# A bias laid out as 128 rows instead of broadcast by its transfer, filler moved, and a new order of a vision kernel

**Trace summary.** How to read it: one execution, slowest core, us unless ns; L and a number is a source line. 1 busy time by engine, 2 the same in 40 slices (tenths; PEclk the granted TensorE clock), 3 DMA queues, 4 the chain that set the end, 5 groups by cost and what they waited for, 6 DMA issues and landing times.

```text
span 105.7 us, 2485 instructions; the slowest of 8 cores (101.8 to 105.7 us)
## 1 busy us (share of the span) xinstructions
PE 94.4 (89%) x949; PEld 87.6 (83%) x949; DVE 70.3 (66%) x221; ACT 48.4 (46%) x118; POOL 44.1 (42%) x54
## 2 busy tenths in 40 slices
PE   5997979399988999999999999989899999999840
PEld 5996969299987999996998899979799978786620
DVE  0047485668079938459575478999999884872880
ACT  0727452456286053965736422111539646594100
POOL 4000002060877919594629924899483430000000
PEclk9999999966999999999999999999999999999996
DMA  2999999899920000000000000000000000000284
GB/s 66 188 200 249 260 323 214 227 235 264 347 84 0 3 0 6 3 0 0 0 6 0 0 0 0 0 9 0 0 0 3 6 0 0 0 6 0 58 246 151
DMA packets 4955, 8.34 MB, mean 79 GB/s; under 512 B 480, under 2 KB 4064, under 8 KB 4944
## 3 DMA queue, kind: packets, MB, share of 16 engines
q1 hardware_dynamic: 4944, 8.20, 28.5%
HBM read 6.99 MB, written 1.20 MB: 77 GB/s over the span
## 4 chain that ended last, share of the span: by engine, by line
PE 39%; DMA 20%; DVE 17%; POOL 7%; ACT 5%; issue 4%; SPq 2%; DVEq 0%; ACTq 0%; POOLq 0%
PE bank L1026 35%; DMA x_raw<-in_x 20%; PE bank L1192 3%; POOL x_lo L381 3%; POOL rstd L389 2%; DVE h L863 2%; DVE st L707 2%; DVE spec_lo L730 2%; DVE h L766 2%; POOL slot_norm L429 2%; DVE x_lo L686 1%; ACT L581 1%; SPq L346 1%; SPq L353 1%; ACT x_hi L475 1%
## 5 line engine op out<-in xcount | busy, mean ns | idle before, releaser
L1026 PE MATMUL bank<-w_tok_hi,x_hi 128*98 128x192 f32 x96 | 24.3, 268 | 4.2 <-DVE x_lo L686 2.2
L1026 PE MATMUL bank<-w_tok_lo,x_hi 128*98 128x192 f32 x96 | 23.5, 260 | 0.0
L1026 PE MATMUL bank<-w_tok_hi,x_lo 128*98 128x192 f32 x96 | 23.5, 260 | 0.0
L1026 PEld LDWEIGHTS bank<-w_tok_hi,x_hi 128*98 128x98 f32 x96 | 16.0, 172 | 5.1 <-DVE x_lo L686 2.6
L1026 PEld LDWEIGHTS bank<-w_tok_lo,x_hi 128*98 128x98 f32 x96 | 15.9, 173 | 0.0
L1026 PEld LDWEIGHTS bank<-w_tok_hi,x_lo 128*98 128x98 f32 x96 | 15.9, 173 | 0.0
L1026 PE MATMUL bank<-w_tok_hi 128*98 128x192 f32 x97 | 15.6, 277 | 0.0
L389 POOL TENSOR_TENSOR rstd<-var,neg_halves 98x2 f32<-98x2 f32 (+1 forms) x7 | 5.2, 746 | 18.5 <-issue 15.9
L1026 PE MATMUL bank<-w_p,mix 96*98 96x192 f32 (+1 forms) x64 | 11.9, 328 | 0.5 <-DVE h L766 0.5
L1026 PEld LDWEIGHTS bank<-w_tok_hi 128*98 128x98 f32 x97 | 11.2, 164 | 0.9 <-issue 0.9
L413 POOL TENSOR_TENSOR u_spec<-v_own,v_cross 98x384 f32<-98x384 f32 x8 | 8.7, 1089 | 6.5 <-DVE v_own L752 3.7
(11 more groups left out here) (113 smaller groups left out, 210.2 us busy)
## 6 DMA issues: line engine op xcount, KB each, us to landing
x_raw<-in_x SPq DMA_DIRECT2D x5, 588.0 KB, 13.3
x_raw<-in_x SPq DMA_DIRECT2D x9, 196.0 KB, 6.6
out<-h SPq DMA_DIRECT2D x8, 147.0 KB
w_tok<-in_w_tok SPq DMA_DIRECT2D x3, 192.0 KB, 5.4
pack<-in_pack SPq DMA_DIRECT2D x1, 514.0 KB, 13.9
pack<-in_pack SPq DMA_DIRECT2D x1, 428.8 KB, 15.5
w_p<-in_w_p SPq DMA_DIRECT2D x1, 192.0 KB, 13.4
pack<-in_pack SPq DMA_DIRECT2D x1, 162.0 KB, 10.8
```

The lines of the kernel that those rows point to most:

```text
L1026: return nc.tensor.matmul(dst, lhsT, rhs, start=start, stop=stop)
```

**Starting point.**

| | us |
|---|---|
| time, median of 3 runs (lowest, highest) | 107.54 (107.4, 108.06) |
| the profiled execution's own time | 107.56 |
| its span on cores 0 to 3 | 101.8, 104.3, 105.2, 105.7 |
| its span on cores 4 to 7 | 102.4, 105.5, 102.2, 105.1 |
| busy on core 3: TensorE, VectorE, ScalarE, GpSimd | 94.4, 70.3, 48.4, 44.1 |

**Computes.**

```python
def _L0_tok_ref(images, W, b):
    ...
    return jnp.einsum('bnd,de->bne', x, W) + b     # 196 tokens x 768 -> 192
...
h = _L0_tok_ref(x, L0_tok_W, L0_tok_b)
h = h + _L0_attn_ref(_layernorm(h, axis=-1), L0_attn_W_A, L0_attn_W_V, L0_attn_W_proj, L0_attn_b_proj)
h = h + _L0_ffn_ref(_layernorm(h, axis=-1), L0_ffn_slot_params, L0_ffn_scale, ...)
return h
```

**Patch.** The bias is laid out on the host as 128 equal rows, and its transfer, as large as before and at the same place in the queue, reads a row of its own for each partition. Filler: five warm-up products at first, one after the first weights have come, then two between the first and second chunk and two between the second and third. The orders of the calls of all engines change; no call of the computation is added or left out, and the count of later filler stays at 97, at other places. Four cuts of the diff: the transfer, ScalarE's list, TensorE's list, the host. GpSimd's and VectorE's lists are reordered in the same manner.

```diff
             for j in range(NCH):
                 load_chunk(1, j)
-            sp.dma_start(b_tok[:, :],
-                         tok_b.rearrange("(o e) -> o e", o=1).to_broadcast([128, DIM])).then_inc(s_btok, 16)
+            sp.dma_start(b_tok[:, :], tok_b).then_inc(s_btok, 16)
             for j in range(NCH):
                 load_chunk(2, j)
...
-            load_table(ACT.Exp, 0)
             patches_high(3)
             normed(0)
+            value_weights_high()
             patches_high(4)
-            value_weights_high()
             patches_high(5)
+            spectra_high(0)
+            normed(1)
+            normed(2)
...
+            slots_out(1)
             gelu(0)
             combine_out(0)
-            slots_out(1)
-            combine_out(1)
             y_out(0)
             gelu(1)
+            combine_out(1)
             y_out(1)
...
-            warm_up(8)
+            warm_up(5)
             pe.wait_ge(s_wtok[0], 16)
-            warm_up(2)
-            pe.wait_ge(s_xc[0][0], 16)
-            warm_up(1)
-            pe.wait_ge(s_whi, 1)
             warm_up(1)
             first_chunk(0)
+            warm_up(2)
             first_chunk(1)
+            warm_up(2)
             first_chunk(2)
             embed_chunk(1, 0)
...
             embed(3)
+            forward(0)
             embed(4)
+            forward(1)
+            values(0)
+            forward(2)
+            values(1)
             embed(5)
-            forward(0)
             embed(6)
-            forward(1)
-            forward(2)
-            values(0)
-            values(1)
+            embed(7)
             forward(3)
-            embed(7)
+            forward(4)
...
+            expert_down(1)
             expert_up(0)
-            expert_down(1)
+            keep_warm(6, before_combine=True)
             combine(0)
...
-    shared = {"tok_b": W["L0_tok_b"], **laid_out(W)}
+    shared = {"tok_b": np.broadcast_to(W["L0_tok_b"], (128, DIM)), **laid_out(W)}
```

More of the change, by code:

```diff
@@ L437, in _ @@
             rstd(0)
+            value_weights_low()
             sums(0)
             rstd(1)
-            patches_low(5)
             rstd(2)
-            value_weights_low()
-            rstd(3)
             sums(1)
             sums(2)
+            patches_low(5)
+            rstd(3)
+            slot_roots()
+            rstd(4)
             sums(3)
-            rstd(4)
+            sums(4)
             rstd(5)
-            sums(4)
-            slot_roots()
+            rstd(6)
             sums(5)
-            rstd(6)
             sums(6)
@@ L603, in _ @@
             chunk_high(2, 2)
-            load_table(ACT.Exp, 0)
             patches_high(3)
             normed(0)
+            value_weights_high()
             patches_high(4)
-            value_weights_high()
             patches_high(5)
+            spectra_high(0)
+            normed(1)
+            normed(2)
+            spectra_high(1)
+            spectra_high(2)
             patches_high(6)
             patches_high(7)
[L612 to L615, removed]
+            load_table(ACT.Exp, 0)
             normed(3)
-            spectra_high(2)
-            spectra_high(3)
-            values_out(0)
             normed(4)
             normed(5)
+            values_out(0)
+            values_out(1)
+            spectra_high(3)
             normed(6)
-            values_out(1)
+            spectra_high(4)
             values_out(2)
             values_out(3)
-            spectra_high(4)
+            normed(7)
+            spectra_high(5)
             heads_exp(0)
-            normed(7)
             soft_out(0)
-            spectra_high(5)
             spectra_high(6)
+            values_out(4)
             coefs(0)
-            values_out(4)
             spectra_high(7)
@@ L639, in _ @@
             heads_exp(1)
+            mixed_sine(1)
             soft_out(1)
-            mixed_sine(1)
             coefs(1)
@@ L647, in _ @@
             mixed_sine(6)
+            mixed_sine(7)
             unit(0)
             unit(1)
-            mixed_sine(7)
             unit(2)
+            unit(3)
             turned_units(0)
-            unit(3)
             turned_units(1)
-            unit(4)
             turned_units(2)
             turned_units(3)
+            unit(4)
             logits_out(0)
@@ L660, in _ @@
             turned_units(5)
+            dispatch_exp(0)
             turned_units(6)
             turned_units(7)
-            dispatch_exp(0)
+            dispatch_out(0)
             logits_out(1)
-            dispatch_out(0)
+            dispatch_exp(1)
             combine_exp(0)
-            dispatch_exp(1)
             dispatch_out(1)
@@ L903, in _ @@
             embedded(0)
+            stats1(0)
             chunk_low(1, 2)
             chunk_low(2, 0)
-            stats1(0)
             chunk_low(2, 1)
+            moments(0)
             chunk_low(2, 2)
+            shift(0)
             embedded(1)
-            moments(0)
             patches_low(3)
-            shift(0)
             stats1(1)
             embedded(2)
+            stats1(2)
             moments(1)
-            stats1(2)
             patches_low(4)
+            embedded(3)
+            shift(1)
             moments(2)
-            shift(1)
-            embedded(3)
-            embedded(4)
+            spectra_low(0)
             shift(2)
             stats1(3)
+            embedded(4)
+            stats1(4)
+            spectra_low(1)
+            spectra_low(2)
+            square_slots()
             moments(3)
-            stats1(4)
             patches_low(6)
+            patches_low(7)
+            shift(3)
             embedded(5)
-            shift(3)
             stats1(5)
[L930 to L933, removed]
+            moments(4)
+            scale_slots()
+            shift(4)
             embedded(6)
-            moments(4)
             stats1(6)
             moments(5)
[L938 to L941, removed]
             embedded(7)
-            scale_slots()
             stats1(7)
             moments(6)
-            head_max(0)
+            shift(5)
+            spectra_low(3)
             spectra_low(4)
             shift(6)
+            head_max(0)
+            spectra_low(5)
             head_norm(0)
-            spectra_low(5)
             spectra_low(6)
             own_products(0)
+            spectra_low(7)
             own_products(1)
-            spectra_low(7)
             own_products(2)
@@ L958, in _ @@
             head_norm(1)
+            own_products(3)
+            mixed_sums(1)
             residual(0)
-            own_products(3)
             stats2(0)
-            mixed_sums(1)
             own_products(4)
-            own_products(5)
             mixed_sums(2)
@@ L967, in _ @@
             stats2(1)
+            own_products(5)
+            mixed_sums(3)
+            residual(2)
             moments2(0)
-            mixed_sums(3)
             own_products(6)
-            residual(2)
+            mixed_sums(4)
             own_products(7)
-            mixed_sums(4)
+            residual(3)
             stats2(2)
-            residual(3)
+            mixed_sums(5)
             stats2(3)
-            mixed_sums(5)
-            unit_scale(0)
[L979 to L983, removed]
+            residual(4)
+            stats2(4)
+            mixed_sums(6)
+            moments2(1)
+            residual(5)
+            unit_scale(0)
+            stats2(5)
+            mixed_sums(7)
             moments2(2)
-            stats2(5)
+            residual(6)
             unit_scale(1)
-            mixed_sums(7)
-            residual(6)
+            stats2(6)
             moments2(3)
-            stats2(6)
-            unit_scale(2)
             moments2(4)
             residual(7)
+            unit_scale(2)
+            stats2(7)
             unit_scale(3)
-            stats2(7)
             unit_scale(4)
@@ L1000, in _ @@
             unit_scale(5)
+            slot_max(0)
             unit(7)
             combine_sub(0)
-            slot_max(0)
             slot_recip(0)
             slot_max(1)
+            slots_normed(0)
             combine_sub(1)
-            slots_normed(0)
+            slot_recip(1)
             combine_norm(0)
-            slot_recip(1)
             slots_normed(1)
@@ L1302, in _ @@
             embed(3)
+            forward(0)
             embed(4)
+            forward(1)
+            values(0)
+            forward(2)
+            values(1)
             embed(5)
-            forward(0)
             embed(6)
-            forward(1)
-            forward(2)
-            values(0)
-            values(1)
+            embed(7)
             forward(3)
-            embed(7)
+            forward(4)
             values(2)
             values(3)
-            forward(4)
+            forward(5)
             head_tokens(0)
-            forward(5)
+            forward(6)
             values(4)
             turn_soft(0)
-            forward(6)
+            forward(7)
```

(55 more changed lines are left out.)

**After the run.** Run time went down by 5.5%.

| | us | ratio to before, 95% interval |
|---|---|---|
| before, 4 runs | 107.47 (106.63 to 108.06) | |
| after, 4 runs | 101.66 (101.19 to 113.38) | 0.945 (0.936 to 0.954) |
| forecast | 105.9 (104.0 to 107.6) | 0.985 |

One execution after, of 113.38 us, had the four cores of one die at a mean clock of 0.82 to 0.85; it is left out of the ratio and of the median of 101.55 us that the text uses, as the two slowest of the last experiment are there. The change thus takes 5.9 us off, where 1.6 us was forecast. In the profiled executions the spans of the eight cores are 98.0 to 100.0 us, where they were 101.8 to 105.7 us: the cores differ by 2.0 us in place of 3.9, and the fastest of them is 3.8 us faster too.

A forecast was written before the change was run, and what follows sets the result against it. Input transfers were taken to bound the first 30 us, and TensorE, almost without a gap, the time from about 31 us. The sum was 107.5 - 0.5 - 0.6 - 0.5 = 105.9 us, range 104.0 to 107.6.

The forecast's parts named there:

- 0.5 us for the order: All engines' call order: TensorE's 2.2 us wait for low parts on core 3 partly softened, down product earlier; 0.5 us saved.
- The slow one-row transfer: Load stage, 10 to 15 us: all 128 bias packets read one 768-byte row slowly; core 5 loses 2.6 us, core 3 0.5.
- 0.5 + 0.6 us: Core 3's load stage: 0.5 us lost between 10 and 15 us, 0.6 us counted for its second loss at 20 to 26.
- The term of 1.1 us: The bias transfer's two savings on core 3, 0.5 us at 10 to 15 us and 0.6 us at 20 to 26 us.
- The feared way to a slower kernel: Load stage: contention stays, less early filler and products between chunks delay embedding or lose core 3's clock; 1.5 us, 109.0 us; slower 0.10.
- The tail: Second group's down product ahead of first group's up product may soften a part of the wait; within the order's 0.5 us.

The follow-up runs named there:

- the last experiment: The kernel after with the old order up to the last values on every engine: 102.71 us, ratio 0.961; two more runs took 104.13 and 105.00.

**Why the direction was right and the size was wrong.**

**The main cause is the new order of the calls, with the filler that moved along behind the values.** With the bias transfer alone changed, the kernel took 104.88 us where the kernel before took 106.80 us on the same chip; the whole change takes it to 101.55 us. With the orders and filler changed and the old transfer kept, it took 103.80 us. So the transfer is worth 1.9 us and the orders about 3 us of the 5.9 us; by the intervals that is 1.1 to 2.6 us and 2.2 to 3.6 us. The two medians of the whole change (107.47 and 101.55 us) are not of the same chip as these. On the chip of these runs the whole change without its early filler gave 4.9 us (106.80 to 101.91 us), and the missing 1 us is inside the interval of the ratio (0.936 to 0.954, which is 1.9 us wide). The places of the 97 later filler products were never changed apart from the calls behind the values, so their share is open.

**Counting only 0.5 us for the order was the step that failed.** It measured about 3 us, six times as much. The forecast read one wait, TensorE's 2.2 us behind the low parts on the slowest core, and let the order "soften a part" of it. It never added up TensorE's idle time on a core that no transfer had disturbed. That sum stood in the profile before: on core 4, 2.1 us idle between 10 and 54 us and 1.1 us between 54 and 84 us. The change leaves 0.8 us and nothing, so 2.4 of the 3.2 us went. That the sum itself is so near the measured 3 us is in part luck. With the new order up to the last values alone, the last product of the values came at 52.5 us in place of 54.1 us and the kernel took 102.96 us; with the new order behind them alone, the last values to the last up product took 40.2 us in place of 41.6 us and the kernel took 102.71 us. Both of these had the bias in rows. Forward transforms and values now stand between the embeddings, so TensorE has them to do while the low parts of the next image are made; that this is what saves the time is the likely reading, and no run moved these calls without the rest. Behind the values, TensorE's waits of 0.5 us each for a finished row of h and for a finished mix are gone.

**The slow one-row transfer: right in mechanism, mis-sized.** The forecast read from core 5 (DMA engines 0.83 busy, 146 GB/s) that the bias's packets were slow, and expected cores 1, 5 and 7 to come near the 101.8 us of an undisturbed one. They were slow: the 128 packets of the bias had a median of 183 ns on core 5 and of 36 ns on core 0, and with the rows alone of 36 ns on all cores. All cores then moved 287 to 307 GB/s between 10 and 15 us, cores 1, 5 and 7 took 102.6 to 103.1 us, and all spans were 101.1 to 103.1 us. But it counted 0.5 + 0.6 us, as core 3 seemed to lose little to the bias between 10 and 15 us and only in part to it later (241 GB/s between 20 and 26 us). That later loss went wholly: core 3 moved 303 GB/s there with the rows alone. The term of 1.1 us measured 1.9 us. Slow packets were not the only way to that loss, though: with the rows in place and the old order up to the values, one core still waited 1.8 us for low parts and fell to half clock, and its execution took 105.00 us where the fastest took 102.50. The same broadcast, put back, stalled cores 1, 3 and 6 (66 to 86 GB/s for three microseconds) where it had been 1, 5 and 7 before, so the slowest core of one profile is a poor guide to what the transfer costs the kernel: the cores hit change, and the metric takes the worst of eight.

The Trainium skill, DMA: Bandwidth & Descriptors, "Rules for kernel authors", says that a DMA whose outermost dimension is smaller than 16, such as a leading broadcast, is confined to at most that many of the 16 engines. Here the outermost dimension is the 128 partitions, and the trace agrees that nothing was confined on core 5: its engines were 0.83 busy while it moved 146 GB/s, and the bias's packets alone took 2.1 us of all 16, against 0.3 us on core 0. On cores 1 and 7 the engines were 0.74 and 0.58 busy, so part of the loss there was waiting.

**The filler.** The forecast gave it no price. For the early filler that was right: with the old one back the kernel took 101.91 us against 101.55 us, which the intervals don't tell apart. For the later filler it was not tried. The feared way to a slower kernel, a lost clock through less filler, did not come.

**The tail.** That the second group's down product stands ahead of the first group's up product was expected to help a little. Gelu 1 starts 0.22 us after the start of y instead of 0.46 us. From the last logits to the last up product the new order takes 9.3 us in place of 10.1 us, but six filler products fewer stand there, some 0.5 us, and the stretch ahead of it grew from 11.1 to 11.7 us with four more. The two together gave 0.2 us, so the swap gave little at most; it was not tried apart.

**What stays open** is why some cores stall on the shared row and their neighbours don't. Not tried: a bias of 16 distinct rows, or the broadcast on one core alone.

**What to carry to other kernels.**

Where one engine is busy all but a few per cent of the span, add up its idle time stage by stage on an undisturbed core: that sum (3.2 us here, of which 2.4 us went) shows where a better order can save, and was a better estimate of the 3 us than a fraction of the longest wait. Filler counts as busy in it and must be counted by stage beside it. A change of order counts only if every engine's list moves along: against the bias in rows alone (104.88 us), the new order up to the values gave 1.9 us with all lists moved, and with ScalarE's emptying of the values' banks left at its old place it cost 5.5 us (110.41 us). A small transfer that moves little while the DMA engines read as busy holds up all that is queued behind it, so a constant for all partitions is laid out in memory as one row each rather than broadcast by its transfer.

**What was not expected of the hardware.**

A one-row broadcast of 96 KB held a core to 59 to 86 GB/s for three microseconds, on three of eight cores in each of two profiles, with DMA engines 0.47 to 0.87 busy. In either profile these were of different neighbouring pairs (1, 5, 7 and 1, 3, 6), and their neighbours (0, 4, 6 and 0, 2, 7) moved 268 to 319 GB/s meanwhile. The fourth pair (2 and 3, and 4 and 5) had no such stall but moved 214 to 252 GB/s per core between 16 and 20 us, both of them. The bias's 128 packets took 1.1 to 2.5 us of all 16 engines on the stalled cores and 0.3 us on their neighbours, which read such a row as well. With a row for each partition, in six profiles, every core moved 281 GB/s or more between 10 and 13 us and 292 or more between 16 and 20 us.

The same idle time does not cost the same on all cores. In the profile before, TensorE of core 3 waited 1.8 us for low parts until 20.8 us and had a clock of 0.72 between 20 and 26 us; core 2 waited 1.9 us until 20.2 us and 1.8 us until 25.5 us and kept the full clock. Core 1 of the kernel after has such a wait too (1.8 us until 19.5 us) and kept it. With ScalarE's emptying of the values' banks left behind at its old place, TensorE was busy for 7.35 to 7.59 of 9 us on all eight cores; two of them then ran at clock 0.51 (that is 1.2 GHz of 2.4) for ten microseconds and ended about 5.5 us later than the rest, which kept the full clock, and in the other executions other cores did. The Trainium skill, TensorE: Matmul & The Clock Gate, "Loop structure matters more than you think", says that "Whether your matmuls stay warm is determined by your loop nest"; this run agrees, as only the order of the calls had changed against a kernel that kept its clock, and adds that the order decides the risk and not which core pays.
